# Attention scores issued twice on TensorE, with a fixed turn of three PSUM banks

### What does this kernel compute?

```python
q = (x_q @ W_q.T).reshape(b, nq, H, HD)
c_kv = x_kv @ W_kv_down.T
c_sel = c_kv[jnp.arange(b)[:, None, None], indices]
kv = (c_sel @ W_kv_up.T).reshape(b, nq, K, 2, H, HD)
k, v = kv[:, :, :, 0], kv[:, :, :, 1]
scores = jnp.einsum('bqhd,bqkhd->bqkh', q, k) * SCALE
attn = jax.nn.softmax(scores, axis=2)
out = jnp.einsum('bqkh,bqkhd->bqhd', attn, v).reshape(b, nq, d)
return out @ W_out.T
```

### What does the change do?

Each first-orientation score matmul is issued `PACE` = 2 times with the same operands into the same bank, each with `start=True`, so that the second overwrites the first with the same values; only the second signals. And the banks of the score tiles, in both orientations, no longer follow the number of fills: tile by tile they take the three banks in turn.

```diff
         def plan_scores(hd):
             for i in range(NT):
-                plan.add(("s", hd, i), 0, 1, 7)
+                plan.add(("s", hd, i), (0, 1, 7)[(hd * NT + i) % 3])
...
             for t in range(NT):
                 for n in range(HG):
-                    plan.add(("sT", g * HG + n, t), 2, 3, 6)
+                    plan.add(("sT", g * HG + n, t), (2, 3, 6)[((g * NT + t) * HG + n) % 3])
...
         SLOTS = NG * NT
+        PACE = 2
...
                 f = opened(b, ("s", hd, i))
-                pe.matmul(f.ap[:, :], stack["q"][g][0:3 * HD, hd % HG, i * P:(i + 1) * P],
-                          stack["k"][g][0:3 * HD, hd % HG, :], start=True, stop=True).then_inc(f.full, 1)
+                for _ in range(PACE):
+                    ins = pe.matmul(f.ap[:, :], stack["q"][g][0:3 * HD, hd % HG, i * P:(i + 1) * P],
+                                    stack["k"][g][0:3 * HD, hd % HG, :], start=True, stop=True)
+                ins.then_inc(f.full, 1)
```

### What did one profiled run look like?

How to read it: one execution, slowest core, us unless ns; L and a number is a source line. 1 busy time by engine, 2 the same in 40 slices (tenths; PEclk the granted TensorE clock), 3 DMA queues, 4 the chain that set the end, 5 groups by cost and what they waited for, 6 DMA issues and landing times. The chain is left out here.

```text
span 405.9 us, 4837 instructions; the slowest of 8 cores (392.3 to 405.9 us)
## 1 busy us (share of the span) xinstructions
PE 325.5 (80%) x1540; PEld 223.6 (55%) x1540; DVE 293.1 (72%) x883; ACT 144.2 (36%) x290; POOL 68.8 (17%) x86
## 2 busy tenths in 40 slices
PE   0487797899999889839999999598986869588813
PEld 0246485343333333329999756598985658355602
DVE  1599645799998956784686588759889687683562
ACT  0302252044535665104224222366453222554200
POOL 7212300000000000030265401134000001420020
PEclk9869565555555755775799999899998596955756
DMA  7707487000403000005045101640000000000000
GB/s 118 219 2 109 48 113 148 0 2 0 107 0 105 2 2 0 0 14 195 0 111 156 46 2 29 165 140 2 0 2 0 2 0 0 0 2 0 1 0 26
DMA packets 24913, 18.98 MB, mean 47 GB/s; under 512 B 6616, under 2 KB 22552, under 8 KB 24888
## 3 DMA queue, kind: packets, MB, share of 16 engines
q1 hardware_dynamic: 23336, 18.25, 19.4%
q10 hardware_dynamic: 1552, 0.42, 0.8%
HBM read 15.13 MB, written 0.26 MB: 38 GB/s over the span
## 5 line engine op out<-in xcount | busy, mean ns | idle before, releaser
L858 DVE SCALAR_TENSOR_TENSOR probs<-e,cntT 128x512 f32<-128x512 f32 x64 | 42.4, 682 | 8.0 <-ACT e L638 8.0
L833 DVE CUSTOM_DVE_ANT_0 bank<-bank,mask 128x512 f32<-128x512 f32 x64 | 43.4, 697 | 3.3 <-PE bank L1076 3.3
L638 ACT ACTIVATE e<-bank 128x512 f32<-128x512 f32 x64 | 34.2, 596 | 25.2 <-PE bank L1089 23.6
L1076 PE MATMUL bank<-k_stack,q_stack 48*128 48x512 f32 x64 | 40.7, 716 | 2.2 <-DVE mx L833 2.2
L1089 PE MATMUL bank<-q_stack,k_stack 50*128 50x512 f32 x64 | 37.8, 684 | 2.3 <-ACT e L638 2.2
L1089 PEld LDWEIGHTS bank<-q_stack,k_stack 50*128 50x128 f32 x64 | 16.9, 293 | 31.0 <-issue 19.9
L1100 PE MATMUL bank<-probs,v 128*32 128x512 f32 x128 | 29.4, 1011 | 0.7 <-DVE probs L858 0.7
L1076 PEld LDWEIGHTS bank<-k_stack,q_stack 48*128 48x128 f32 x64 | 17.9, 301 | 16.8 <-DVE mx L833 12.0
L1845 PE MATMUL bank<-e_w_high,wqkv_high 128*128 128x256 f32 x64 | 19.2, 300 | 9.2 <-DVE wqkv_low L1668 9.1
L511 POOL TENSOR_TENSOR rstd<-ve,neg_half 128x4 f32<-128x4 f32 x2 | 2.1, 1054 | 132.8 <-DVE ve L704 132.8
L1845 PE MATMUL bank<-wqkv_high,e_nT_high 128*128 128x384 f32 x64 | 23.8, 372 | 0.0
(11 more groups left out here) (372 smaller groups left out, 776.0 us busy)
## 6 DMA issues: line engine op xcount, KB each, us to landing
room<-in_L_ffn_w_dram SPq DMA_DIRECT2D x8, 512.0 KB, 3.7
q_stack<-wqkv_high SPq DMA_DIRECT2D x12, 128.0 KB, 5.5
k_stack<-wqkv_high SPq DMA_DIRECT2D x8, 128.0 KB, 5.7
room<-in_L_ffn_k_proj_dram SPq DMA_DIRECT2D x2, 512.0 KB, 4.9
m_fw_raw<-in_L_ffn_o_proj_dram SPq DMA_DIRECT2D x1, 1024.0 KB, 5.3
m_fw_raw<-in_L_attn_w2T_dram SPq DMA_DIRECT2D x1, 1024.0 KB
ft<-in_xT_dram SPq DMA_DIRECT2D x1, 512.0 KB, 8.7
x<-in_x_dram SPq DMA_DIRECT2D x1, 512.0 KB, 12.7
```

The lines of the kernel that those rows point to most:

```text
L638: act.activation(e[:, k % AHEAD, :], f.ap[:, :], ACT.Exp).then_inc(f.read, 1)
L833: dve.tensor_tensor_reduce(f.ap[:, :], f.ap[:, :], mask[:, i, :], 1.0, TINY, ALU.add, ALU.max, mx[:, i, hd:hd + 1]).then_inc(f.read, 1)
L858: dve.scalar_tensor_tensor(out=probs[:, k % (2 * HG), :], in0=e[:, k % AHEAD, :], scalar=1.0, in1=cntT[:, t, :], op0=ALU.min, op1=ALU.mult ...
L1076: pe.matmul(f.ap[:, :], stack["q"][g][0:3 * HD, hd % HG, i * P:(i + 1) * P], stack["k"][g][0:3 * HD, hd % HG, :], start=True, stop=True).t ...
```

### How long did it take before?

| | |
|---|---|
| time, median of 3 runs | 406.39 us (404.66 to 406.84) |
| profiled execution, its own time | 407.7 us |
| span of its slowest core (core 7) | 405.9 us |
| spans of the eight cores | 392.3 to 405.9 us |
| PE busy | 325.5 us (80%) |
| DVE busy | 293.1 us (72%) |
| ACT busy | 144.2 us (36%) |
| first-orientation score matmuls (L1076) | x64, 40.7 us, mean 716 ns |
| turned score matmuls (L1089) | x64, 37.8 us, mean 684 ns |
| maxima (L833) | x64, 43.4 us, mean 697 ns |
| weighing (L858) | x64, 42.4 us, mean 682 ns |

### What was predicted before the run?

VectorE was to stay the bound, with waits to win: 1 us in the first tiles, about 1.5 of 2 us idle behind, some spread between cores (no size given). Forecast 404.0 us, range 399 to 412.

### Faster or slower?

The edit cost 3.0% of the run time.

The changed kernel takes 418.67 us (median of 4 runs, 417.43 to 419.92) against 405.58 us for the kernel before on the same chip: a ratio of 1.030, with a 95% interval of 1.0256 to 1.0345. It is 13 us slower. The profiled execution took 417.43 us; its slowest core is core 6, with a span of 415.6 us. The median span of the eight cores went from 400.1 to 413.0 us. In some executions the cores of one half of the chip take longer at a lower clock; ratios and intervals leave those executions out and the medians further down do not, and the two filler kernels have too few others for a ratio.

What follows compares the result with a forecast made beforehand.

Steps and rivals of the forecast that it cites:

- what the third bank is worth: First 16 tiles: three banks from the start remove VectorE's wait, 12.3 to about 10.4 us, at most 1.9 us gained.
- the price of a doubled tile at clock 0.50: First 16 tiles: 0.86 us of TensorE against 0.65 of VectorE, 13.7 us in all, a loss of 1.4 us.
- that a saturated TensorE would get its full clock: Score stage: doubled scores saturate TensorE, so the clock rises early to 1.00 and holds for much of the stage.
- what the clock would be worth: Score stage at clock 1.00: a doubled tile costs about 0.43 us, below VectorE, which stays the bound.
- the size of the other side: Score stage with the clock staying at 0.50: 1.4 + 7 us more, about 415 us; slower by over 0.5% had chance 0.30.
- counter-case: Strongest way to a slower kernel: clock stays at 0.50 in the score stage, about 415 us; slower by over 0.5%: 0.30.
- 8.4 us more: Clock staying at 0.50: 1.4 us in the first 16 tiles and 7 us in the four slots that share rows.
- the 24 scores that the prediction called hidden: Slots with score and turned score in different array rows: the double hides, 5.4 us against a slot of about 5.3.

Runs made afterwards that it cites:

- the two filler kernels: Changed kernel with each doubled score's first matmul replaced by a bfloat16 filler product, on 128 partitions (449.49 us) or the score's 48 rows (418.95 us); kernel before 406.63.
- the wide filler: Changed kernel with each doubled score's first matmul replaced by a bfloat16 product of 512 columns on all 128 partitions; 449.49 us against 406.63 for the kernel before.

### Why was the prediction wrong?

**The main cause.** The second matmul of each first-orientation score makes TensorE, at half its clock, the engine that bounds the stage in place of VectorE. On the slowest core TensorE was busy for 52.00 of 52 us in the mixed stretch, where scores of later heads run among turned scores, and VectorE for 42.45; before, VectorE was busy for 46.34 of 48. A doubled score takes 0.86 us of TensorE against 0.65 us of VectorE. With the fixed turn of banks alone the kernel takes 404.17 us against 406.63 (ratio 0.9923); with the second matmul alone it takes 420.75 (ratio 1.0327); with three copies in all 444.96 (against 407.13 on another chip, ratio 1.0936). The third copy's 26 us are nearly its 64 matmuls at 0.43 us each, 27.5 us: once TensorE is the bound, a further matmul is paid almost in full.

**Right: what the third bank is worth.** The prediction gave at most 1.9 us for the wait of VectorE in the first 16 tiles. With the banks alone the maxima stood 0.65 us apart, and the first score to the first turned score took 17.2 us instead of 19.1. Its reading of that wait was off in a detail: the 0.20 us in its rows is a wait of TensorE for a maximum, while VectorE waited 0.23 to 0.42 us in each of six pairs, 1.7 us together.

**Right: the price of a doubled tile at clock 0.50.** The prediction had 0.86 us for a doubled score against 0.65 us of VectorE. The maxima stood 0.85 to 0.86 us apart after the change. It gave 1.4 us more for the first 16 tiles. From the first score to the transposes of their maxima the time went from 13.3 to 14.9 us, 1.6 us more. Another 0.8 us came in the eight tiles behind them, which also run before the first turned score and which the prediction did not charge.

**Wrong, and the step that decided: that a saturated TensorE would get its full clock.** The prediction expected the clock to go from 0.50 to 1.00 early and to hold, which made a doubled tile cost 0.43 us and left VectorE the bound. On five of the eight cores it did not rise while scores were issued, and on the other three it held for 7 to 10 us. TensorE ran 32 score matmuls without a gap for 14.02 us at 0.50, and on the slowest core it was busy for all of 88 to 140 us at 0.50. Between 80 and 150 us the clock rose twelve times on the eight cores before, and three times after (cores 1, 3 and 7); with three copies it rose on one core only, once. So VectorE was not the bound, and its waits for scores grew from 3.3 to 12.2 us where the prediction had them won.

By the Trainium skill, TensorE: Matmul & The Clock Gate, Part 1, the gate follows how busy TensorE has been, and the section "Why this matters for your kernels" advises to keep TensorE continuously busy for the full rate. In this case the trace does not agree: it shows TensorE busy for 14.02 us without a gap, and for 52.00 of 52 us later, at 0.50.

The prediction took its rule from one rise, on core 0 at 112 us after a full stretch. That a rise came after full windows did not show that full windows bring a rise: the same core had been full since 88 us without one.

**Half right: what the clock would be worth.** While it was up, the copies cost nothing that shows. With three copies the one core that ran at 1.00 for 44 us kept VectorE at 39.93 of 40 us. It took 55.4 us from the first turned score to the last maximum against 79.8 on the seven others and 54.1 on most cores before, and ended after 419.3 us; the seven others ended after 436.2 to 443.5 us. In the changed kernel the three cores with a rise have spans of 407.1 to 411.0 us and the five without one 412.6 to 415.6 us. The saving at the full clock is as predicted; its condition was not met.

**Wrong: the size of the other side.** The prediction's counter-case, the clock staying at 0.50, was what happened, and it put it at about 415 us; 418.67 was measured. Its 8.4 us more stand against 13.1 measured. A slot is four turned scores, four scores and the value products of the mixed stretch. It charged 7 us for the four slots of ten whose scores and turned scores share rows of the array, and nothing for the six others, where a score runs beside a turned score. From the first turned score to the last maximum the time grew by 11.3 us. The term left out is the transposes on TensorE: a group of four slots is 2 x 5.4 + 2 x 7.1 us of products plus 0.95 and 1.04 us for the transposes of the maxima and of the outputs, 27.0 us; 26.8 were measured, against 21.4 before. Over ten slots that is 6 x 5.4 + 4 x 7.1 = 60.8 us of products and about 5 us of transposes; 65.4 were measured. Before the change these transposes fell into TensorE's slack beside VectorE; afterwards there was none. Doubling only the 24 scores that the prediction called hidden, with the fixed turn of banks, cost 5 us more than the banks alone (ratio 1.0049 against 0.9923), with groups of four slots of 23.5 us.

**What stays open** is what raises the clock here. A filler on all 128 partitions was to tell whether narrow matmuls are the reason, but each filler and score took 1.27 us together instead of 0.86, so it did not make a dense stream; the clock rose on two cores of eight, late, and the kernel took 449.49 us. The traces hold a hint in the same direction. The clock never rose in the 14 us in which only narrow scores ran. Within the 3 us before each of the twelve rises of the kernel before and the three of the changed one, TensorE had run a score and a turned score side by side, in different halves of its rows, for 0.2 to 1.3 us (counting 0.43 us from each start). Six to eight instants in ten of the mixed stretch have such a pair as close behind them, though, and the two rises with the wide filler, which itself lies in both halves, had no such pair for 7 us. So this is a hint and no cause.

### What carries over to other kernels?

Extra matmuls issued to hold TensorE's clock are a wager: if the clock does not rise, each is paid at the half rate, here about 0.43 us apiece, as soon as TensorE becomes the bound. Before making it, add up all that TensorE does in one round at the lower clock, transposes and value products too, and compare it with the round of the engine that bounds; here 20.1 us of TensorE per four slots (2 x 3.65 + 2 x 5.4 us of products and 2.0 us of transposes) stood against 21.4 us measured with VectorE as the bound. That left 1.3 us of room, and 16 more matmuls take 6.9 us. And keep a change of bank assignment apart from such an addition: here its gain of 0.8% vanished in a loss of 3.3%.

### What did the runs show of the hardware that was not expected?

- TensorE ran at the half clock for 14.02 us without a gap, and on five of the eight cores of the changed kernel for 52.00 of 52 us, with no rise. Matmuls of 48 rows filled all of the 14.02 us; in the later stretch value products on 128 rows and 32 columns take 1.93 us of every 5.4 to 7.1.
- How long the clock stayed up varied widely. In this stretch it fell after 7 us in the kernel before, after 3 to 10 us with the new banks and no copies, after 7 to 10 us with two copies (three cores), after 44 us with three copies (the one core that rose) and after 37 us with the wide filler (two cores). With three copies or the wide filler rises were rare and long; with so few of them, that the extra matmuls held the clock is not shown.
- A bfloat16 filler of 128 rows and an fp32r score of 48 rows, in turn, took 1.27 us a pair at 0.50, with 0.54 us from filler to score and 0.73 us from score to filler. Two matmuls in the same 48 rows took 0.86 us a pair, and 0.88 us where one of them was bfloat16.
- A score and a turned score in different halves of the array start in the same instant at 0.50 and at 1.00 alike, and still a doubled score beside them is not free, as its second copy is a turn of 0.43 us in its own half.
